# Five in place of six of sixteen probability tiles through DRAM, in the 32-wide attentions of a four-attention kernel

### What does this kernel compute?

```python
def _mha(x, ctx, wq, bq, wk, bk, wv, bv, wo, bo, mask):      # HEADS = 16, HEAD_DIM = 32
    q = _linear(x, wq, bq).reshape(B, N, HEADS, HEAD_DIM).transpose(0, 2, 1, 3)
    k = _linear(ctx, wk, bk).reshape(B, M, HEADS, HEAD_DIM).transpose(0, 2, 1, 3)
    v = _linear(ctx, wv, bv).reshape(B, M, HEADS, HEAD_DIM).transpose(0, 2, 1, 3)
    scores = jnp.einsum('bhqd,bhkd->bhqk', q, k) / np.sqrt(HEAD_DIM).astype(np.float32)
    if mask is not None:
        scores = jnp.where(mask == 0, NEG, scores)
    attn = jax.nn.softmax(scores, axis=-1)
    out = jnp.einsum('bhqk,bhkd->bhqd', attn, v)
    return _linear(out.transpose(0, 2, 1, 3).reshape(B, N, D), wo, bo)
...
x = _L0_xattn_ref(x, ctx_1024, ctx_1024, fside_Bx1xSxS2_0, mask_Bx1x1xS2_ik0, ...)
x = _ln(x + _mha(x, x, sa_..., mask), ln1_g, ln1_b)
x = _ln(x + _mha(x, memory, ca_..., None), ln2_g, ln2_b)
h = jax.nn.relu(_linear(x, ff_w1, ff_b1))
x = _ln(x + _linear(h, ff_w2, ff_b2), ln3_g, ln3_b)
```

### What does the change do?

In the batches named by `FEWER` the last place of `SENT` is dropped, so the tile at place 10 of each group of sixteen is turned by TensorE and copied out of PSUM by VectorE, where it was split by VectorE, written to DRAM and fetched back.

```diff
 SENT = {"L0a": (0, 2, 4), "L0b": (0, 2, 4), "SA": (0, 2, 4, 6, 8, 10), "CA": (0, 2, 4, 6, 8, 10)}
+FEWER = {("SA", 0), ("CA", 0), ("CA", B - 1)}
...
 def sent(st, b):
 
     every = st.per_group * NT
-    return tuple(k for k in range(16 if st.name == "SA" and b == B - 1 else st.steps) if k % every in SENT[st.name])
+    places = SENT[st.name][:-1] if (st.name, b) in FEWER else SENT[st.name]
+    return tuple(k for k in range(16 if st.name == "SA" and b == B - 1 else st.steps) if k % every in places)
```

### What does the profiler show before the change?

One profiled execution on the slowest core, in us unless ns is written; L12 is line 12 of the kernel. 1 busy time (PEld: TensorE's weight loads), 2 busy tenths in 40 slices (PEclk: granted clock), 3 DMA queues, 4 the chain that ended last, 5 costly groups with the idle time before them and its releaser, 6 DMA issues.

```text
span 3879.5 us, 63399 instructions
## 1 busy us (share of the span) xinstructions
PE 3734.3 (96%) x20588; PEld 2777.1 (72%) x20588; DVE 2706.7 (70%) x5753; ACT 2234.4 (58%) x4852; POOL 1952.3 (50%) x1981
## 2 busy tenths in 40 slices
PE   9999999999999998999999998999999989999999
PEld 6767777677777766676677766666666768888887
DVE  6666666577777768888888887888888863444334
ACT  6555555555555546888888777778777752111111
POOL 5545445444544445777777666667676632112101
PEclk9999999999999999999999999999999999999999
DMA  6677667545455566666666547666666673122200
GB/s 190 196 206 210 199 190 201 144 134 143 133 136 135 131 183 176 173 172 170 165 174 167 139 150 188 177 167 162 163 167 167 176 220 97 59 70 70 67 28 33
DMA packets 867943, 584.64 MB, mean 151 GB/s; under 512 B 641824, under 2 KB 690976, under 8 KB 866592
## 3 DMA queue, kind: packets, MB, share of 16 engines
q1 hardware_dynamic: 853648, 538.63, 52.3%
q10 hardware_dynamic: 13968, 41.95, 3.2%
HBM read 189.29 MB, written 237.50 MB: 110 GB/s over the span
## 4 chain that ended last, share of the span: by engine, by line
PE 41%; ACT 7%; POOL 6%; issue 5%; DVE 5%; DMA 1%; SPq 0%; DVEq 0%; POOLq 0%; ACTq 0%
PE psV L1599 6%; POOL QS L2436 5%; PE psT L1568 4%; PE psS L1547 4%; PE psS L1492 3%; PE psS L1494 3%; PE psS L1493 3%; PE psJ L1492 3%; PE psJ L1494 3%; PE psJ L1493 3%; ACT PR L1879 3%; PE psT L1492 2%; PE psT L1493 2%; PE psT L1494 2%; ACT plain L1898 1%
## 5 line engine op out<-in xcount | busy, mean ns | idle before, releaser
L2436 POOL TENSOR_SCALAR QS<-QK 32x1024 fp32r<-32x1024 f32 (+2 forms) x1152 | 1237.7, 1074 | 869.0 <-DVE QK L2098 441.6
L1879 ACT ACTIVATE PR<-PR,MN 128x512 f32<-128x512 f32 x1536 | 1101.5, 718 | 631.0 <-DVE MN L2080 528.0
L2080 DVE CUSTOM_DVE_ANT_0 PR<-psS,RAW 128x512 f32<-128x512 f32 x1024 | 693.5, 682 | 421.0 <-PE psS L1544 331.0
L1568 PE MATMUL psT<-ID,PR 128*128 128x128 f32 x3912 | 597.2, 275 | 57.2 <-ACT PR L1879 55.5
L1568 PEld LDWEIGHTS psT<-ID,PR 128*128 128x128 f32 x3912 | 472.4, 141 | 190.5 <-ACT PR L1879 100.0
L1599 PE MATMUL psV<-plain 128*32 128x512 f32 (+1 forms) x3072 | 509.8, 611 | 18.9 <-DMA plain<-split_rows 12.4
L1547 PE MATMUL psS<-QS 128*128 128x512 f32 x1024 | 453.4, 444 | 25.3 <-DVE PR L2084 11.1
L2084 DVE TENSOR_SCALAR_CACHE_REDUCE PR<-psS 128x512 f32<-128x512 f32 x512 | 345.0, 682 | 104.8 <-PE psS L1547 102.9
L1918 ACT ACTIVATE PR<-psS,COLS 128x512 f32<-128x512 f32 x128 | 88.3, 690 | 565.9 <-PE psS L1494 565.8
L2176 DVE COPY plain<-psT 128x512 f32<-128x512 f32 x530 | 361.3, 682 | 0.0
L1898 ACT ACTIVATE plain<-psT 128x512 f32<-128x512 f32 x448 | 263.1, 587 | 94.5 <-PE psT L1568 93.4
(11 more groups left out here) (162 smaller groups left out, 8425.4 us busy)
## 6 DMA issues: line engine op xcount, KB each, us to landing
split_rows<-plain SPq DMA_DIRECT2D x366, 256.0 KB, 2.6
split_rows<-RAW SPq DMA_DIRECT2D x192, 256.0 KB, 2.4
x<-Y SPq DMA_DIRECT2D x96, 256.0 KB, 2.4
RAW<-x SPq DMA_DIRECT2D x96, 256.0 KB, 3.7
Y<-x SPq DMA_DIRECT2D x96, 256.0 KB, 3.4
kept_c<-R SPq DMA_DIRECT2D x32, 512.0 KB, 4.3
kept<-ROWS SPq DMA_DIRECT2D x32, 512.0 KB, 3.5
R<-kept_c ACTq DMA_DIRECT2D x8, 2048.0 KB, 8.9
```

The source lines that it names most:

```text
L1568: mm = nc.tensor.transpose(dst[:, kt * P:(kt + 1) * P], prob(st, k)[:, kt * P:(kt + 1) * P], ID[:, :])
L1879: nc.scalar.activation(prob(st, k), prob(st, k), ACT.Exp, bias=MN[:, k % 8:k % 8 + 1], scale=-1.0, accum_out=row_sums(st, SM, g)[:, qt, j: ...
L2080: nc.vector.tensor_tensor_reduce(out=prob(st, k), in0=psS[:, n % 2], in1=FB[:, k % NT], scale=-st.scale, scalar=BIG, op0=ALU.add, op1=ALU. ...
L2436: nc.gpsimd.tensor_scalar(to, pair, 1.0, 1.0, ALU.mult, ALU.mult).then_inc(stacked, 1)
```

### What were the times without the change?

| | |
|---|---|
| median of 3 runs (lowest to highest) | 3888.73 us (3888.34 to 3889.3) |
| profiled execution: time, span | 3881.32 us, 3879.5 us |
| PE (matmul) busy | 3734.3 us, 96% |
| DVE busy | 2706.7 us, 70% |
| ACT busy | 2234.4 us, 58% |
| POOL busy | 1952.3 us, 50% |
| transposes of P (line 1568) | x3912, 597.2 us busy, 57.2 us idle before |
| copies to split_rows from plain and RAW | x366 and x192, 256.0 KB each |
| granted clock of TensorE, mean | 0.995 |

### What did the forecast say?

The prediction took TensorE to set the pace: 3888.7 us, plus 34 us of transposes, minus 9 us for a quarter absorbed and a few us of fetch waits, gives 3914 us, range 3896 to 3927 us.

### Faster or slower?

Run time stayed within half a per cent, down by 0.13%.

The changed kernel takes 3878.5 us (median; 3876.5 to 3884.5), the kernel before, timed beside it, 3883.5 us (3874.5 to 3890.4): a ratio of 0.9987, 95% interval 0.9981 to 0.9993. The forecast was 3914 us. The profiled execution took 3878.93 us with a span of 3877.1 us.

What follows compares the result with a forecast made beforehand.

Steps and rivals of the forecast that it cites:

- TensorE sets the pace, and the middle batches change too: In SA TensorE is busy 569.5 of 600 us; middle batches are laid out as batch 0, so sixty tiles change.
- 0.56 us for four transposes: On TensorE, each changed tile adds four overlapping transposes taking 0.56 us; sixty tiles make 34 us at full pace.
- A quarter absorbed: On TensorE, a quarter of the 34 us of added transposes falls into time in which it waits anyway.
- A few us of fetch waits: TensorE's waits for fetched tiles, 3.4 us in 600 us of SA: a few us of them absorb added work.
- The base: Whole kernel before the change, the time from which the forecast's sum starts: 3888.7 us.
- the pool of waits: TensorE's waits for exp and fetched tiles, scaled to 15 batches of about 97 us, some 1455 us: 48 us.
- The strongest way to the other side: Without VectorE's splits, which delay row minima and exp, and the late fetches, all 48 us of waits vanish: 3875 us.

### Why was the prediction wrong?

**The outcome.** 3878.5 us against 3883.5 us, a gain of 5 us, where 3914 us and a loss of 25 us were forecast from a base of 3888.7. The change makes the twelve middle batches of the two attentions 7.4 us longer. It brings that back, and some us more, in three batches at the seams between stages (the first of the 32-wide self attention, the first and the last of the 32-wide cross attention behind it), where TensorE's product with V no longer waits for a tile that is fetched from DRAM too late, at the price of the wait and of half clock around its end. This main cause is shown: with a single tile in each of these three batches taken off the way through DRAM, three tiles in all, the kernel took 3872.5 us against 3885.4 (ratio 0.9966, 0.9954 to 0.9978), a larger gain than the change's with its sixty tiles (0.9987, 0.9981 to 0.9993). With five places in the three batches alone it was 0.9974 (0.9963 to 0.9985). With all six places kept, and only the write and the fetch of one of them cut to one row, it was 0.9965 (0.9951 to 0.9978).

**TensorE sets the pace, and the middle batches change too: right.** They became longer, by 0.50 us each in the self attention and 0.75 us in the cross attention. That the table of slots is laid out as batch 0 for all the middle ones was read rightly: with those batches left at six places they went back to 104.85 and 105.37 us (104.76 and 105.33 before).

**0.56 us for four transposes: too much.** It was taken from the first weight load to the next instruction's weight load. The first load runs while the matmul before it streams (it started at 1809.81 us, the first transpose at 1810.04), and from one start to the next the four take 0.35 us, with 0.09 us more behind them: 0.44 us, 1.76 us a batch, 26 us for sixty in place of 34. Four transposes carried out twice one step earlier than the change's cost 1.40 (self attention) and 1.68 us (cross attention) a middle batch. The Trainium skill, "TensorE: Matmul & The Clock Gate", "Step-by-step: what each phase is for", says that TensorE pulls weight loads ahead of matmuls under way. These starts agree with it.

**A quarter absorbed: wrong, and the step that failed most in the middle batches.** The forecast let a quarter of the transposes fall into waits of TensorE, because they stand at places of their own and not at its waits for exp. Of 1.76 us a batch 0.50 us was left in the self attention and 0.75 us in the cross attention, so 57 to 72% was given back. The forecast looked only at what the transposes themselves wait for. What counts is the next wait behind them on another engine's chain that had started ahead of them. The score at step 32 of a batch can't start before GpSimd has stacked its head. It starts 5.34 us after the score at step 28 before the change and 5.37 after, though 0.44 us of transposes has come in between. The same is seen at the first score of the next batch in the self attention, at score 48 in the cross attention, and at one wait of a transpose for exp in each. Four transposes added at that very place, with VectorE's and the DMA engines' work unchanged, lengthened the self attention's middle batches by 0.53 us, as the change did. The doubled ones one step earlier, ahead of the projection that feeds GpSimd, lengthened them by 1.40 us.

In the cross attention the place does not explain all: transposes added there cost 1.63 us against the change's 0.75. Of that difference 0.57 us come with a wait for exp that stands there only in front of the added transposes, since the exp of a tile that goes through DRAM sits a quarter of a slot later. The other 0.31 us lies ahead of score 38, where a wait for exp shrank from 0.65 to 0.20 us with the change and to 0.56 us with the added transposes; why is open. VectorE's split alone is small: with it cut to nearly nothing the middle batches gained 0.32 and 0.10 us.

**A few us of fetch waits: far too little, and the step that turned the sign.** The waits were read in a stretch of middle batches, where they are 3.4 us in 600, and spread over all. The sum even left only 0.5 us for them: it took 9 us off 34 us of transposes, and a quarter of 34 is 8.5. The fetches that cost most are in the batches at the seams: single waits there are 1.3, 3.4 and 3.4 us, next to loads of x, rows and kept weights, with TensorE's granted clock at 0.50 around the end of each of them. With such a wait of 3.4 us gone the first batch of the cross attention took 5.05 us less from one score to the next. By the forecast's own terms the middle batches (48 tiles) were to cost 20 us and the three at the seams (12 tiles) 5 us; they cost 7.4 us and brought 7.9 us in the traces. Taking one tile of each off the way through DRAM brought 9.6 us in the traces and 12.9 us in the timed medians.

**Two smaller slips.** The base, 3888.7 us, was the median of three executions; that of 21 was 3883.5, so 5 us of the miss is the base's. And a batch was put at about 97 us, where the middle ones take 105 us and those at the seams up to 119; the pool of waits would have been 53 us in place of 48 us.

**The strongest way to the other side** was named as VectorE's relief taking away all waits for exp, with 3875 us. The time came near that figure by chance: the waits for exp in the two attentions went from 52.5 to 46.7 us only.

**What stays open.** Why the fetch at a seam is late in one kernel and not in another. In the first batch of the cross attention it took 8.0 us to land, in the last one it was issued late and took 3.4 us. With the kept weights loaded later the wait left step 36 of the first batch and a wait of 2.96 us came at step 52. With the transposes doubled, all tiles still through DRAM, the wait in the first batch was gone (113.5 us in place of 118.7) and in the last it was 6.93 us (118.5 us in place of 111.4). So each seam's share in one trace is uncertain; that the late transfers cost some 10 us in all rests on the timed executions.

### What carries over to other kernels?

Read the seams by themselves: a wait for a transfer at a stage's first or last batch may be worth more than all that the same edit does in the other batches, and it is paid a second time if TensorE's clock falls behind it. For work added to the engine that sets the pace, ask which chain on another engine ends the next wait and whether it started ahead of the added work; if it did, the work is free up to that wait's length, and here it was not free one step earlier, ahead of the work that feeds that chain. And look for which calls take a default argument: a table meant for batch 0 was used for all the middle ones, and with the change kept to the named batches the ratio was 0.9974 (0.9963 to 0.9985) in place of 0.9987 (0.9981 to 0.9993).

### What did the runs show of the hardware?

Transposes whose records have a mean of 275 ns start 109 ns apart, so neither mean times count nor the time of their weight loads is their price. Around the end of a wait of 3.38 us the granted clock was 0.50 for 6.8 us, 5.5 us of it behind the wait, and sixteen matmuls that take 1.92 us took 3.64 us. Transposing fetches of 256 KB took from 3.0 to 8.0 us to land in one stretch of 32 us with a DMA share of up to 1.21; the median in a middle batch was 3.4 us.
